# Splitting a 64-row second product over two halves of the output partitions in the first expert layer

## The chip, the cores and the metric

The kernel runs on one core of one Trainium2 chip. The metric is the device time of one execution in microseconds, and the median of several executions is compared. Besides that one execution was profiled: its trace gives every instruction of the engines with its start and duration. The engines are TensorE (PE for its matmuls, PEld for its weight loads), VectorE (DVE), ScalarE (ACT), GpSimd (POOL) and SyncE (SP), which only issues transfers here. A "q" behind an engine's name (ACTq) marks an entry of its sequencer, such as the issue of a transfer.

## The reference

A block of two transformer layers over x of shape (2, 1024, 256), all in 32-bit floats: cross-attention, then a layer with causal attention and a first expert layer, then a second cross-attention and a second expert layer. The part that is changed lies in the first expert layer. Each of 2048 tokens picks two of 8 experts; each expert takes at most 320 rows of 256 numbers, and each row passes two products with a relu between them:

```python
xe = xf[tok]                                            # 8 x 320 x 256
h = jax.nn.relu(jnp.einsum('ecd,edf->ecf', xe, w1))     # 8 x 320 x 512
ye = jnp.einsum('ecf,efd->ecd', h, w2) * gates[..., None]   # 8 x 320 x 256
```

(In the kernel `x` is normalised ahead of this, and the gates are applied later, when each token gathers its two rows of `ye`.)

## The kernel before

Each engine has its own program, written out by hand, and the engines wait for one another through counting semaphores. The stages follow one another: projections, causal attention (eight pairs of a batch row and a group of four heads), routing of the tokens to the experts, the first expert layer, the second cross-attention, the second expert layer. They share the on-chip memory, so a stage starts when its inputs are there and its space is free.

**The first expert layer.** Routed rows are scattered to `xe_dram` by GpSimd and loaded expert by expert by SyncE (`load_rows`), with the weights `W1E` (`load_w1e`) and `W2E` (`load_w2e`). Rows, weights and results have two buffers, `n` = 0 and 1, taken in turn. An expert's 320 rows are three blocks of 128, 128 and `TAIL` = 64 rows. TensorE's work for an expert is `rows_T` (6 transposes of the rows), `expert_h` (first product, 8 matmuls) and `expert_y` (second product, 12 matmuls); each of these 32-bit matmuls stands in the trace as two weight loads and two matmuls, so `expert_y` has 24 of each, 8 of them for the last 64 rows. They are interleaved over neighbouring experts by a loop: `expert_h(e + 1)`, `rows_T(e + 2)`, `expert_y(e)`; after the loop come `expert_h(7)`, `expert_y(6)` and `expert_y(7)`.

**The second product.** `expert_y(e)` waits for the relu of expert e (`me_hs`, made by VectorE in line 1236), for the copy of the result before (`me_ys`), and for its weights. The stationary operand is a block of `HTE`, the hidden rows transposed: 128 columns for the blocks of 128 rows, 64 for the last one. The moving operand is `W2E`, 256 columns. There are four steps f over the 512 hidden numbers, added up in the accumulator memory `ye_ps`. The last block writes partitions 0 to 63 only.

**The way out.** ScalarE copies the two full blocks (line 840, 128 partitions x 512) and the last block (line 841, 64 partitions x 256) to the buffer `YEB`, counts `me_ys`, and issues two stores to `ye_dram` (lines 830 and 831), each of which adds 16 to `me_out` when it lands. Before it copies expert e it waits until all stores of the experts before have landed (line 839). After the last expert, GpSimd waits for all of `me_out` (line 676) and gathers two rows for each token (line 682), from which VectorE builds the input of the second cross-attention. SyncE waits for the same count and then loads `WQ1` and `WO1` (lines 551 to 553).

**Another place that matters to the reading.** In the causal attention, `weighted` (line 1559) makes the four heads' products with stationary operands of 32 columns, each of which writes a strip of 32 partitions of its own:

```python
for h in range(GH):
    last = nc.tensor.matmul(PS[VW * h:VW * (h + 1), 6, q0:CW], VS[:, n, j, h, :], PB[:, k % 2, h, q0:CW],
                            start=(j == 0), stop=(j == CT * (c + 1) - 1))
```

In the second expert layer, `h5` (line 1889) makes 32 matmuls for a block in a row, each with 128 stationary and 128 moving columns in 32-bit floats.

Of the kernel before, what the change touches and what calls it, by code (L numbers as in the profile page):

```python
# [34 lines left out]
def build_program(nc, x_in, ctxT_in, const_f_in, const_b_in, rope_in,  # L35
# [6 lines left out]
    ALU, ACT, AX = mybir.AluOpType, mybir.ActivationFunctionType, mybir.AxisListType  # L42
    ds = bass.ds

    P = 128
    B, S, D = x_in.shape
# [17 lines left out]
    E = 8  # L64
# [4 lines left out]
    FC0 = F0 // P  # L69
    CAP = 320  # L70
# [11 lines left out]
    with ctx:  # L82
# [3 lines left out]
        def sem(name):  # L86
            return ctx.enter_context(nc.semaphore(name))
# [6 lines left out]
        ye_dram = nc.dram_tensor("ye_dram", (SLOTS0 + 1, D), f32, kind="Internal").ap()  # L94
# [123 lines left out]
        for i in range(NK):  # L218
            w = (i % CT + 1) * P
# [18 lines left out]
        def share():  # L238

            cost = [nh * w for _, _, nh, _, w, _ in UNITS]  # L240
            width = [CW - q0_of(c, j) for c, j in STAGES]
            rate = sum(cost) / sum(width)
            cut, done, u = [], 0, 0
            for k in list(range(MSTG, NSTG)) + list(range(MSTG)):
                if k == 0:
                    lead = u
                done, u0 = done + width[k] * rate, u
                while u < NU and sum(cost[:u]) + cost[u] / 2 <= done:
                    u += 1
                cut.append((u0, u))  # L250
            assert u == NU
            return cut[NSTG - MSTG:] + cut[:NSTG - MSTG], lead
# [44 lines left out]
        HTE = c3r((2, FC0, CAP))  # L297
        assert c3.at <= BUFS * GH * S // 2
        W1E = c3r((2, KC, F0))
        W2E = c3r((2, FC0, D))  # L300
        YEB = c3r((2, 3, D))
        TAIL = CAP - 2 * P
        ld_5 = sem("ld_last_experts")
        ld_3, ld_w1e, ld_w2e, ld_xe = (sem("ld_phase3"),) + tuple([sem(f"ld_{w}{n}") for n in range(2)] for w in ("w1e", "w2e", "xe"))
        (p3_yT, p3_yTs, p3_o, p3_h, p3_ms, p3_r, p3_xc, p3_xT, p3_xTs, p3_lg, p3_lgs) = (
# [14 lines left out]
        ye_ps = PS[:, 6:8, :].rearrange("p a (t d) -> p (a t) d", t=2)  # L320
# [96 lines left out]
        FIRST = 1  # L417
# [11 lines left out]
        def _(sp):  # L429
# [82 lines left out]
            def load_rows(e, n):  # L512
                sp.dma_start(XEB[:, n, 0:2], xe_dram[ds(e * CAP, 2 * P)].rearrange("(a p) d -> p a d", p=P)).then_inc(ld_xe[n], 16)
                sp.dma_start(XEB[0:TAIL, n, 2], xe_dram[ds(e * CAP + 2 * P, TAIL)]).then_inc(ld_xe[n], 16)

# [32 lines left out]
            sp.wait_ge(p3_lg, NCH)  # L548
            sp.wait_ge(p3_lgs, NCH)
            sp.wait_ge(me_y, E)  # L550
            sp.wait_ge(me_out, 32 * E + FIRST)
            for a, b in ((WQ1, wq1_in), (WO1, wo1_in)):
                sp.dma_start(a, b).then_inc(ld_4, 16)
            sp.wait_ge(s_gath, 16 * 2 * CT * 2)
# [38 lines left out]
        def _(pool):  # L593
# [79 lines left out]
                                                 in_=XF[:, t, :], in_offset=None, bounds_check=SLOTS0 - 1,  # L673
                                                 oob_is_err=False).then_inc(s_scat, 16)

            pool.wait_ge(me_out, 32 * E + FIRST)
            pool.wait_ge(s_fill, 16 * NFILL)

            def gather(c):
# [40 lines left out]
            for j in range(NT1):  # L720
                n = j % 2
# [6 lines left out]
        def _(act):  # L728
# [99 lines left out]

            def send_rows(e, n):
                act.dma_start(ye_dram[ds(e * CAP, 2 * P)].rearrange("(a p) d -> p a d", p=P), YEB[:, n, 0:2]).then_inc(me_out, 16)  # L830
                act.dma_start(ye_dram[ds(e * CAP + 2 * P, TAIL)], YEB[0:TAIL, n, 2]).then_inc(me_out, 16)

            def evac_xT(e, n):
                act.wait_ge(me_xT, e + 1)
# [1 line left out]

            def expert_rows(e, n):
                act.wait_ge(me_y, e + 1)
                act.wait_ge(me_out, 32 * e + FIRST)
                nc.scalar.activation(YEB[:, n, 0:2], ye_ps[:, 0:2], ACT.Copy)  # L840
                nc.scalar.activation(YEB[0:TAIL, n, 2], ye_ps[0:TAIL, 2], ACT.Copy).then_inc(me_ys, 1)
                act.wait_ge(me_ys, e + 1 + FIRST)
                send_rows(e, n)

# [7 lines left out]
            with act.Fori(0, E // 2 - 1) as it:  # L852
                for n in range(2):
                    evac_xT(2 * it + n + 2, n)
                    expert_rows(2 * it + n, n)
            expert_rows(E - 2, 0)
            expert_rows(E - 1, 1)

            act.wait_ge(me_ys, E + FIRST)
# [556 lines left out]
        def _(pe):  # L1416
# [4 lines left out]
            for m in range(KC):  # L1421
                for k in range(KC):
                    last = nc.tensor.matmul(PS[:, m, 0:B * LK], wk0[:, k, m * P:(m + 1) * P], ctxT[:, k, :],
                                            start=(k == 0), stop=(k == KC - 1))
                last.then_inc(pre_k, 1)
            pe.wait_ge(ld_w, 16 * 4)
            for b in range(B):
                for k in range(KC):
                    last = nc.tensor.matmul(PS[0:LK, 5 + b, 0:D], ctxT[:, k, b * LK:(b + 1) * LK], wv0[:, k, :],
                                            start=(k == 0), stop=(k == KC - 1))  # L1430
            last.then_inc(pre_k, 1)
            pe.wait_ge(pre_ks, KC)
            for m in range(KC):
                for k in range(KC):
                    nc.tensor.matmul(PS[:, 2 + m, 0:B * LK], wq0T[:, k, m * P:(m + 1) * P], KT0[:, k, :],
                                     start=(k == 0), stop=(k == KC - 1))
            for k in range(KC):
                last = nc.tensor.matmul(PS[0:1, 4, 0:B * LK], bq0[:, k:k + 1], KT0[:, k, :], start=(k == 0), stop=(k == KC - 1))
# [242 lines left out]
            with pe.Fori(0, BITS // BSTEP) as i:  # L1681
                pe.wait_ge(rt_ge, i + 1)
                for t in range(NT):
                    last = nc.tensor.matmul(ncand_ps.rearrange("p j e -> p (j e)"), ones_b, REACH[:, t].rearrange("p j e -> p (j e)"),
                                            start=(t == 0), stop=(t == NT - 1))
# [9 lines left out]
            for m in range(KC):  # L1695
                for k in range(KC):
                    last = nc.tensor.matmul(PS[:, 6 + m, 0:B * LK], WK1[:, k, m * P:(m + 1) * P], CT1[:, k, :], start=(k == 0), stop=(k == KC - 1))
                last.then_inc(k4_k, 1)
            for b in range(B):
                for k in range(KC):  # L1700
                    last = nc.tensor.matmul(PS[0:LK, 4 + b, 0:D], CT1[:, k, b * LK:(b + 1) * LK], WV1[:, k, :], start=(k == 0), stop=(k == KC - 1))
# [5 lines left out]
            def rows_T(e, n, count, first=False):  # L1707
                pe.wait_ge(ld_xe[n], 32 * count)
                if not first:
                    pe.wait_ge(me_xTs, e)  # L1710
                for t, w in ((0, P), (1, P), (2, TAIL)):
                    for k in range(KC):
# [13 lines left out]
            def expert_y(e, n, count):  # L1726
                pe.wait_ge(me_hs, e + 1)
                pe.wait_ge(me_ys, e + FIRST)
                pe.wait_ge(ld_w2e[n], 16 * count)
                for t, w in ((0, P), (1, P), (2, TAIL)):  # L1730
                    for f in range(FC0):
                        last = nc.tensor.matmul(ye_ps[0:w, t, :], HTE[:, n, f, t * P:t * P + w], W2E[:, n, f, :], start=(f == 0), stop=(f == FC0 - 1))  # L1732
                last.then_inc(me_y, 1)

            pe.wait_ge(rt_idx, 1)
# [4 lines left out]
            with pe.Fori(0, E // 2 - 1) as it:  # L1740
                for n in range(2):
                    e = 2 * it + n
                    expert_h(e + 1, 1 - n, it + 1 + n)
                    rows_T(e + 2, n, it + 2)
                    expert_y(e, n, it + 1)
            expert_h(E - 1, 1, E // 2)
            expert_y(E - 2, 0, E // 2)
            expert_y(E - 1, 1, E // 2)

            pe.wait_ge(ld_4, 16 * 2)  # L1750
# [250 lines left out]
```

## Time and profile before

| what | value |
|---|---|
| median of 3 executions | 1145.76 us |
| lowest and highest | 1142.88 and 1147.81 us |
| profiled execution, its own time | 1147.55 us |
| its span, first to last instruction | 1145.7 us |
| mean granted TensorE clock | 0.84 of full |
| PE busy, PEld busy | 860.3 us (75%), 585.4 us (51%) |
| DVE, ACT, POOL busy | 554.9, 316.3, 198.3 us |

The span is what the trace shows; the execution's own time is 1.9 us longer than its span. Busy shares are averages over all stages and say little on one of them. The granted clock is given as a share of 2.4 GHz: 1.00 is 2.4 GHz and 0.50 is 1.2 GHz. Start times in the rows below are us from the span's start.

### The profile page before, as it was taken

The page shows a single profiled execution, that of the slowest core. Times are in us where ns is not written, and L with a number is a line of the kernel's source. Part 1 is how long each engine was busy: PE and PEld are TensorE (multiplying, and loading weights), DVE is VectorE, ACT ScalarE, POOL GpSimd, SP SyncE. Part 2 cuts the span into 40 slices and gives each one's busy share as a digit, 9 for nine tenths or more (in the row PEclk, how much of TensorE's full clock was granted, in tenths as well). Part 3 has the DMA queues.
Part 4 walks back from the last instruction along what each step waited for, and adds up shares of the span by engine and source line. Part 5 has one row for each costly group of instructions (what it writes and reads, how often), then busy time and mean ns, then how long its engine had stood idle before and what let it go on. Part 6 is the DMA issues. An engine that isn't in the chain of part 4 may idle for free. (4 is left out here: it accounts for less than half of the span.)

```text
span 1145.7 us, 15585 instructions
## 1 busy us (share of the span) xinstructions
PE 860.3 (75%) x5277; PEld 585.4 (51%) x5278; DVE 554.9 (48%) x1378; ACT 316.3 (28%) x431; POOL 198.3 (17%) x168
## 2 busy tenths in 40 slices
PE   5788779889789889764220999069999733999995
PEld 4455323434344343454220676047787623999995
DVE  3576667677567774334550111244874430444442
ACT  2132313445345446310000111023333202333330
POOL 0055640000000000000055000334410023111111
PEclk8677758999889999975555999688999766999998
DMA  5012546110110100360012352251100045111110
GB/s 192 1 37 74 190 146 248 57 40 19 57 57 4 54 1 16 129 272 0 1 42 78 119 169 80 66 184 37 38 1 1 1 142 219 41 51 52 52 50 15
DMA packets 59133, 86.90 MB, mean 76 GB/s; under 512 B 10307, under 2 KB 45641, under 8 KB 57287
## 3 DMA queue, kind: packets, MB, share of 16 engines
q1 hardware_dynamic: 49799, 69.29, 18.2%
q0 software_dynamic: 5456, 13.16, 3.5%
q10 hardware_dynamic: 3824, 3.70, 1.0%
q8 instruction: 37, 0.61, 0.2%
q14 instruction: 17, 0.14, 0.0%
HBM read 59.15 MB, written 29.13 MB: 77 GB/s over the span
## 5 line engine op out<-in xcount | busy, mean ns | idle before, releaser
L1038 DVE TENSOR_REDUCE REG<-PS 128x1 f32<-128x512 f32 (+3 forms) x304 | 190.0, 659 | 78.0 <-PE PS L1534 61.3
L810 ACT ACTIVATE REG<-PS 128x1024 f32<-128x1024 f32 (+1 forms) x192 | 145.7, 808 | 174.6 <-PE PS L1549 134.2
L1531 PE MATMUL PS<-XB,REG 96*128 96x512 bf16 (+3 forms) x384 | 121.1, 362 | 37.4 <-DVE REG L1038 28.8
L1531 PEld LDWEIGHTS PS<-XB,REG 96*128 96x128 bf16 x384 | 39.5, 103 | 126.9 <-DVE REG L1038 104.3
L1546 PE MATMUL PS<-REG,XB 99*128 99x512 bf16 (+3 forms) x384 | 95.4, 339 | 4.8 <-DMA REG<-REG 4.2
L1380 DVE TENSOR_SCALAR XF<-PS,XB 128x128 f32<-128x128 f32 x184 | 49.7, 343 | 99.9 <-PE PS L1889 99.9
L1889 PEld LDWEIGHTS PS<-XF,ROWS 128*128 128x128 f32 x736 | 87.1, 195 | 2.8 <-issue 1.7
L1889 PE MATMUL PS<-XF,ROWS 128*128 128x128 f32 x736 | 87.5, 278 | 1.1 <-ACT XF L900 1.1
L1897 PE MATMUL PS<-REG,XF 128*128 x368 | 83.3, 379 | 0.8 <-DVE XB L1392 0.8
L1559 PE MATMUL PS<-REG 128*32 128x512 f32 (+3 forms) x768 | 83.6, 508 | 0.0
L1897 PEld LDWEIGHTS PS<-REG,XF 128*128 128x128 f32 x368 | 68.1, 190 | 9.5 <-issue 1.2
L1236 DVE TENSOR_SCALAR REG<-PS 128x1280 f32<-128x1280 f32 x8 | 11.9, 1492 | 104.0 <-PE PS L1723 104.0
L1546 PEld LDWEIGHTS PS<-REG,XB 99*128 99x128 bf16 x384 | 37.5, 101 | 41.3 <-ACT REG L810 13.7
L905 ACT ACTIVATE ROWS<-REG 128x2048 f32 x23 | 44.0, 1911 | 47.2 <-DMA xs_dram<-ROWS,XB 34.6
L1534 PE MATMUL PS<-CB 128*128 128x128 bf16 x256 | 54.8, 240 | 0.0
L682 POOL DMA_INDIRECT REG<-ye_dram,REG x32 | 33.0, 1031 | 108.8 <-DMA ye_dram<-REG 99.7
L1549 PE MATMUL PS<-CB 128*128 128x128 bf16 x256 | 51.1, 228 | 0.0
L723 POOL DMA_INDIRECT out_dram<-XB,XF x23 | 22.5, 978 | 155.0 <-DVE XB L1392 155.0
L1779 PE MATMUL PS<-XB,REG 128*128 128x308 f32 (+2 forms) x128 | 40.8, 466 | 6.8 <-DVE XB L1297 4.5
L1827 PEld LDWEIGHTS PS<-XB,XF 128*128 128x128 f32 x320 | 43.6, 204 | 4.4 <-issue 0.8
L1732 PE MATMUL PS<-REG 128*128 128x256 f32 (+1 forms) x192 | 44.6, 385 | 1.0 <-issue 1.0
L1827 PE MATMUL PS<-XB,XF 128*128 128x34 f32 (+1 forms) x320 | 44.8, 283 | 0.0
(249 smaller groups left out, 1264.5 us busy)
## 6 DMA issues: line engine op xcount, KB each, us to landing
REG<-w_dram SPq DMA_DIRECT2D x16, 1024.0 KB, 11.5
qk_dram<-REG SPq DMA_DIRECT2D x48, 128.0 KB, 1.9
xs_dram<-REG SPq DMA_DIRECT2D x5, 1040.0 KB
REG<-w1e_dram SPq DMA_DIRECT2D x8, 512.0 KB, 3.5
REG<-w2e_dram SPq DMA_DIRECT2D x8, 512.0 KB, 3.6
REG<-qk_dram SPq DMA_DIRECT2D x8, 384.0 KB
XB<-qk_dram SPq DMA_DIRECT2D x8, 384.0 KB
XF<-xs_dram SPq DMA_DIRECT2D x23, 132.0 KB, 2.1
```

What stands on the lines that cost most here:

```text
L810: nc.scalar.activation(PB[:, k % 2, 2 * pair:2 * pair + 2, q0:CW], s_ps[pair][:, :, q0:CW], ACT.Exp, scale=0.25).then_inc(s_sfree, 1)
L1038: last = nc.vector.reduce_max(MXP[:, h0:h0 + nh, i, int(not masked)], src, AX.X)
L1380: last = nc.vector.tensor_scalar(HT5[:, n, f, :], hT5_ps[n][:, f, :], B1C[:, ds(e * FC1 + f, 1)], 0.0, ALU.add, ALU.max)
L1531: last = nc.tensor.matmul(dst, QT[0:QROWS, n, h0 + h, i * P:(i + 1) * P], KT[0:QROWS, n, h0 + h, k0:k0 + w], start=True, stop=not masked)
L1534: last = nc.tensor.matmul(dst[:, w - P:w], identb, mask_q, start=False, stop=True)
L1546: last = nc.tensor.matmul(dst, KT[0:AROWS, n, hh, j * P:(j + 1) * P], QT[0:AROWS, n, hh, c * CW + q0:(c + 1) * CW], start=True, stop=not m ...
L1549: last = nc.tensor.matmul(dst[:, 0:P], identb, mask_k, start=False, stop=True)
L1559: last = nc.tensor.matmul(PS[VW * h:VW * (h + 1), 6, q0:CW], VS[:, n, j, h, :], PB[:, k % 2, h, q0:CW], start=(j == 0), stop=(j == CT * (c ...
L1732: last = nc.tensor.matmul(ye_ps[0:w, t, :], HTE[:, n, f, t * P:t * P + w], W2E[:, n, f, :], start=(f == 0), stop=(f == FC0 - 1))
L1827: last = nc.tensor.matmul(o4f_ps[:, h0 * HW:h1 * HW], PT4[:, j, :], VBD[:, c // CPB, j, 0:h1 - h0, :].rearrange("p h n -> p (h n)"), start ...
L1889: last = nc.tensor.matmul(hT5_ps[n][:, f, :], W1C[n][:, k, f * P:(f + 1) * P], XT5[:, n, k, :], start=(k == 0), stop=(k == KC - 1))
L1897: last = nc.tensor.matmul(y5_ps, HT5[:, n, f, :], W2S[:, ds(at, 1), f, :].squeeze(1), start=(f == 0), stop=(f == FC1 - 1))
```

## The change

The last 64 rows' product is split by the columns of `W2E`. For each step f there are two matmuls in place of one, both with the same 64 stationary columns: one multiplies the first 128 columns of `W2E` and writes partitions 0 to 63, the other multiplies the last 128 columns and writes partitions 64 to 127. The result then stands in 128 partitions x 128 columns where it stood in 64 x 256. ScalarE copies it in that shape, and two stores of 64 rows x 512 bytes put the halves back beside each other in `ye_dram`, so there are three stores for an expert. The counts that are waited for on `me_out` go from 32 to 48 an expert.

```diff
+        DH = D // 2
+        STORES = 3
...
-            sp.wait_ge(me_out, 32 * E + FIRST)
+            sp.wait_ge(me_out, 16 * STORES * E + FIRST)
...
-            pool.wait_ge(me_out, 32 * E + FIRST)
+            pool.wait_ge(me_out, 16 * STORES * E + FIRST)
...
-                act.dma_start(ye_dram[ds(e * CAP + 2 * P, TAIL)], YEB[0:TAIL, n, 2]).then_inc(me_out, 16)
+                for a in range(2):
+                    act.dma_start(ye_dram[ds(e * CAP + 2 * P, TAIL), a * DH:(a + 1) * DH],
+                                  YEB[a * TAIL:(a + 1) * TAIL, n, 2, 0:DH]).then_inc(me_out, 16)
...
-                act.wait_ge(me_out, 32 * e + FIRST)
+                act.wait_ge(me_out, 16 * STORES * e + FIRST)
                 nc.scalar.activation(YEB[:, n, 0:2], ye_ps[:, 0:2], ACT.Copy)
-                nc.scalar.activation(YEB[0:TAIL, n, 2], ye_ps[0:TAIL, 2], ACT.Copy).then_inc(me_ys, 1)
+                nc.scalar.activation(YEB[:, n, 2, 0:DH], ye_ps[:, 2, 0:DH], ACT.Copy).then_inc(me_ys, 1)
...
-                for t, w in ((0, P), (1, P), (2, TAIL)):
+                for t in range(2):
                     for f in range(FC0):
-                        last = nc.tensor.matmul(ye_ps[0:w, t, :], HTE[:, n, f, t * P:t * P + w], W2E[:, n, f, :], start=(f == 0), stop=(f == FC0 - 1))
+                        nc.tensor.matmul(ye_ps[:, t, :], HTE[:, n, f, t * P:(t + 1) * P], W2E[:, n, f, :], start=(f == 0), stop=(f == FC0 - 1))
+
+                for f in range(FC0):
+                    for a in range(2):
+                        last = nc.tensor.matmul(ye_ps[a * TAIL:(a + 1) * TAIL, 2, 0:DH], HTE[:, n, f, 2 * P:CAP], W2E[:, n, f, a * DH:(a + 1) * DH],
+                                                start=(f == 0), stop=(f == FC0 - 1))
                 last.then_inc(me_y, 1)
```

## Rows read from the trace of the kernel before

**Rows 1.** Busy us by stretch: PE, PEld, DVE, ACT, POOL, clock, DMA share, GB/s

```profile
core 0: us, PE busy (x) PEld busy (x) DVE busy (x) ACT busy (x) POOL busy (x), PEclk, DMA share, GB/s
643.00:653.00 10.00, 10.00 (x42) 7.13 (x42) 0.88 (x1) 1.56 (x3) 0.00 (x0) 1.00 0.50 163
...
693.00:703.00 10.00, 10.00 (x45) 7.11 (x44) 1.49 (x1) 1.38 (x3) 0.00 (x0) 1.00 0.24 78
```

**Rows 2.** Waits from 627 to 723 us: who <- whom, total us, times, longest

```profile
POOL REG L682 <- DMA ye_dram<-REG: 99.7, 1, 99.7
...
PE PS L1732 <- issue: 1.0, 1, 1.0
...
PE PS L1723 <- DVE REG L1236: 1.0, 1, 1.0
PE PS L1723 <- ACT REG L835: 0.8, 1, 0.8
```

**Rows 3.** Timeline of one expert, 655 to 667 us: start, length, engine, line, count

```profile
654.67 4.62 PE L1732 MATMUL PS<-REG 128*128 128x256 f32 x20
654.89 2.13 PEld L1732 LDWEIGHTS PS<-REG 128*128 128x128 f32 x10
657.36 1.49 PEld L1732 LDWEIGHTS PS<-REG 128*64 128x64 f32 x8 [0.33 <-issue]
659.23 4.07 PEld L1723 LDWEIGHTS PS<-REG 128*128 128x128 f32 x16 [0.39 <-issue]
```

**Rows 4.** Groups by line and shape, 627 to 723 us: busy us, mean ns, idle

```profile
L1732 PEld LDWEIGHTS PS<-REG 128*128 128x128 f32 x128 | 23.7, 190 | 4.9 <-issue 1.4
...
L1732 PEld LDWEIGHTS PS<-REG 128*64 128x64 f32 x64 | 8.1, 136 | 6.4 <-issue 2.7
```

**Rows 5.** Timeline, the first and the second matmul of 64 columns near 657.4 us

```profile
657.36 0.43 PE L1732 MATMUL PS<-REG 128*64 128x256 f32 x1
...
657.62 0.38 PE L1732 MATMUL PS<-REG 128*64 128x256 f32 x1
```

**Rows 6.** Timeline of a block of the second expert layer, 1021 to 1026 us

```profile
1021.57 3.73 PE L1889 MATMUL PS<-XF,ROWS 128*128 128x128 f32 x32
1025.14 0.38 PE L1877 MATMUL PS<-CF,XF 128*128 128x128 f32 x2
```

**Rows 7.** Timeline, four strips of 32 columns, 128 moving columns, near 187.8 us

```profile
187.82 0.16 PEld L1559 LDWEIGHTS PS<-REG 128*32 128x32 f32 x8 [0.27 <-issue]
...
187.95 0.29 PE L1559 MATMUL PS<-REG 128*32 128x128 f32 x4
```

**Rows 8.** Timeline, the same with 384 moving columns, near 304.2 us

```profile
304.24 0.53 PE L1559 MATMUL PS<-REG 128*32 128x384 f32 x4
...
304.59 0.51 PE L1559 MATMUL PS<-REG 128*32 128x384 f32 x4
```

**Rows 9.** Timeline of the stage's end, 706 to 723 us

```profile
718.63 0.60 ACT L840 ACTIVATE REG<-PS 128x512 f32<-128x512 f32 x1 [5.70 <-PE PS L1732]
719.12 0.36 ACT L841 ACTIVATE REG<-PS 64x256 f32<-64x256 f32 x1
719.52 0.40 ACTq L830 DMA_DIRECT2D ye_dram<-REG  x1
719.95 0.50 ACTq L831 DMA_DIRECT2D ye_dram<-REG  x1
...
722.80 1.07 POOL L682 DMA_INDIRECT REG<-ye_dram,REG  x1 [99.66 <-DMA ye_dram<-REG]
```

**Rows 10.** Groups of ScalarE over the whole span: the nearest shape of 128x128

```profile
L827 ACT ACTIVATE REG<-REG 128x128 f32<-128x128 f32 x1 | 0.3, 309 | 4.5 <-DVE REG L1168 4.5
```

**Rows 11.** Transfers issued from 627 to 723 us: KB each, median us to landing

```profile
REG<-w2e_dram SPq DMA_DIRECT2D x6, 512.0 KB, 3.6
```

**Rows 12.** Issues of line 831, from the view of that line

```profile
DMA to landing us min/median/max: 2.0/3.3/4.0
```

**Rows 13.** Waits from 723 to 800 us, the stage that follows

```profile
DVE ROWS L1254 <- DMA REG<-ye_dram,REG: 27.3, 1, 27.3
```

More of the change, by code:

```diff
@@ L302, in build_program @@
         TAIL = CAP - 2 * P
+        DH = D // 2
+        STORES = 3
+        assert 2 * TAIL == P
         ld_5 = sem("ld_last_experts")
```

## The prediction, made before the change was run

> **What bounds the kernel now.** I read the busy time by stretches first, since the shares over the whole span mix stages. In the first expert layer TensorE's matmul row is busy 10.00 of 10.00 us in each of six stretches from 643 to 703 us, at granted clock 1.00, which is 2.4 GHz; VectorE and ScalarE work at most 1.6 us in each (first and last of the six in [rows 1]). The waits of this stretch agree: TensorE waits 1.0 us for one relu and 0.8 us for one copy of the transposes, both while the stage starts up, and 1.0 us once where the last two second products follow each other (the row says issue; its sequencer stands there at the wait for the copies, `me_ys`); the one long wait is GpSimd's, 99.7 us for the landing of `ye_dram` [rows 2]. So TensorE's queue sets how long the stage takes, and the last store's landing releases what follows. Of the next stage I looked at the waits alone: VectorE waits 27.3 us for the gather from `ye_dram` [rows 13]. A microsecond saved on TensorE for one expert is therefore a microsecond of the end, unless something else comes in its way, and eight experts count.
>
> **What the last 64 rows cost.** In the timeline of one expert the first weight load of 64 columns starts at 657.36 and the next product's first load at 659.23: 1.87 us for 8 matmuls [rows 3]. Undisturbed, a matmul with 256 moving columns follows the one before after 0.216 us: ten loads of the full blocks take 2.13 us, the last of them 0.19 [rows 3, 4], and (2.13 - 0.19) / 9 = 0.216. Eight are 1.72 us, so 0.15 us of the 1.87 is the price of going into and out of the 64-column shape. The first matmul takes 0.26 us to the second instead of 0.216 [rows 5], so about 0.05 of it is a first load that nothing covers, and about 0.1 is left for leaving. The kernel before pays these already, and the change doesn't add another such pair.
>
> **What the change makes of it.** Sixteen matmuls with 128 moving columns replace eight with 256. The question is whether the two that write different halves run at the same time. The kernel has the same form elsewhere: four matmuls one behind the other, 32-bit, each with 32 stationary columns and a strip of partitions of its own. There, eight loads are started within one 0.16 us stretch at 187.82, and the second four matmuls start together at 187.95, that is 0.13 us after the first [rows 7]. With 384 moving columns it is 304.59 - 304.24 = 0.35 us [rows 8]. Four such matmuls in a row would take four times the step of one, so the strips do run beside each other, and each has its own moving data, as in the change. The difference of 0.22 us for 256 columns is the 0.216 of one matmul alone; what is over, 0.02 us, doesn't grow with the columns and is paid once for a round (the first load of 32 columns).
>
> For the step I take the nearest row with 128 moving columns that run on and on: 32 matmuls of 128 x 128 from 1021.57 to 1025.14, 0.112 us each [rows 6]. There each also loads 128 stationary columns; the two halves load 64 each. Each half then has 8 steps (four f, two passes): 8 x 0.112 = 0.89, plus the 0.15 of going in and out, 1.04 us instead of 1.87. That saves 0.83 us an expert, **6.6 us** for eight. Bounds: at best half of 0.216 a step, 0.108, saves 0.86 an expert, 6.9 us; if the 0.02 of the strips' round were paid in every step, 0.13 a step, it is 0.68 an expert, 5.5 us.
>
> **The copies.** 128 x 512 takes 0.60 us and 64 x 256 takes 0.36 [rows 9], so an element more in each partition costs 0.9 ns, and 128 fewer are 0.12 us less; the one copy-like row of 128 x 128 took 0.31 us, 0.05 less, with another function and another source [rows 10]. I take 0.08. It counts twice: ahead of the last product, where TensorE idles 1.0 us for the copies [rows 2], and after it. Ahead of the other six the copies lie beside TensorE's next first product. Together **-0.16 us** (-0.1 to -0.24).
>
> **The third store.** ScalarE issues the stores one by one: the second starts 0.43 us after the first and takes 0.50 to issue [rows 9]. A third starts about 0.03 behind it, so the last landing comes **0.53 us** later. In the turns of the loop this lies beside some 10 us of TensorE's work. At the end it is on the path: GpSimd gathers at 722.80, after the landing, and SyncE's two weight loads, which wait for the same count, move with it but are wanted later. Lower bound 0, if the large first store lands last anyhow. Upper bound 2.5: the second store landed 2.0 us after its issue at best, 4.0 at most [rows 12], and rows of half the length may bring the longer.
>
> **What gets nearer.** A turn, one relu or about 10 us [rows 1], gets shorter by 0.83 us. Weights land 3.6 us after their issue [rows 11] and are issued more than a turn ahead of their use; the relu (1.49 us in a stretch [rows 1]) lies beside transposes and second product, over 5 us. ScalarE's copies wait for the stores of the expert before: those are issued within some 2 us after its own copies began, land at most 4.0 later [rows 12], and the next copies are a turn away. None is late by 0.83 us less, nor by a third store's 0.53.
>
> **Sum.** -6.6 - 0.16 + 0.53 = -6.3 us. The profiled execution took 1147.55 us and would take 1141.3. The median shown is 1.8 below it: **1139.5 us**, 0.55% less. With the bounds, -7.1 to -3.1; single executions of before differ by 0.2% to either side, and the mean clock of 0.84 against 1.00 in this stage says that other stages run at both of its levels, so I give this case 1136.8 to 1143.0.
>
> **Rivals.**
> *The loads lie in the open.* Two halves share the 128 rows of the array, and a load might not run beside the other half's matmul. Each step then pays the 0.05 that the first one pays now [rows 5]: 0.89 + 7 x 0.05 + 0.15 = 1.39 us, 0.48 saved an expert, 3.9 in all, with copies and store 3.5: **1142.2**. Against it: eight loads within 0.16 us while the strips' matmuls begin [rows 7]; loads of 64 columns, 0.136 us long, are hidden in steps of 0.216 today [rows 4]. Chance 0.08.
> The Trainium skill, TensorE: Matmul & The Clock Gate, Part 3: Packing small matmuls — row/col tiling, says that a weight load runs beside a matmul in flight only if it goes to another group of rows, and two column halves use the same rows; by that rule this rival is the forecast, at 1142.2. The strips' rows, where all four use the same 128 rows, don't bear it out.
> *The halves run one after the other.* 16 x 0.112 + 0.15 = 1.94 us, 0.07 more an expert, 0.5 in all, with copies and store +0.9: **1146.7**, no change that can be told. Against it the strips again; for it, that theirs are 32 wide and no row shows two of 64. Chance 0.07.
> *Every change of half drains the array.* Leaving the 64-column shape costs about 0.1 us. If each of the 15 changes of half in a stretch cost 0.09 on top of halves in turn, the stretch would take 1.94 + 1.35 = 3.29 us, 1.4 more, 11.4 in all: **1157.5**. It decides, to over 0.5% slower, from 0.04 us a change. Against it: four strips change three times in a round and the whole round pays 0.02. Chance 0.05.
> The Trainium skill, TensorEngine Tiling (Array Packing), Key Properties, says that a change of the tiling mode drains the engine and a change of the tile alone doesn't; the trace agrees on the first with the 0.1 us at leaving, and by the rule this rival falls.
> *The saved time waits elsewhere*, so that the stage ends when it did: **1146.1**, with the third store's cost alone. No wait in [rows 2] is near enough. Chance 0.03.
>
> **How the numbers follow.** The forecast has 0.77. Within 0.5%, about what a measurement of this kernel can tell from no change, reaches down to 1140.0, just above my 1139.5, so its chance splits: about 0.5 faster, 0.27 within. The within-case takes the loads, the halves in turn and the waiting too, 0.18: 0.45. Slower has 0.05. 1136.8 to 1143.0 holds nearly all of the forecast and most of the first rival, 0.8.
>
> **What would show it.** In the timeline the stretch from the first 64-column load to the next 128-column one is 1.04 us (1.39, 1.94 or 3.3 by the rivals), with matmuls of the two halves starting in pairs every 0.11 us. Gather starts about 6.3 us earlier against the stage's first matmul, third issue 0.5 us behind the second, second copy 0.25 to 0.31 us. I am wrong if the pairs don't overlap, if the store's landing grows by microseconds, or if TensorE's row shows new gaps between products.

## The result, and the profile after

The changed kernel took 1138.26 us in the median of 8 executions (1136.45 to 1145.17), the kernel before 1144.01 beside it (8 executions, 1141.83 to 1150.33). The ratio is **0.9939, with a 95% interval of 0.9914 to 0.9963**: 0.6% faster. (The ratio and its interval are an estimate over all executions and not the quotient of the two medians; these are 5.75 us or 0.50% apart, which the interval holds.) In a second comparison, experiment 8, it was 0.9936 (0.9911 to 0.9962). The forecast was 1139.5 us in 1136.8 to 1143.0, 0.55% less.

First the stretch in question. Timeline of one expert after the change, engine, line and count:

```profile
654.72 0.85 PEld L1741 LDWEIGHTS PS<-REG 128*64 128x64 f32 x16 [0.33 <-issue]
654.72 1.09 PE L1741 MATMUL PS<-REG 128*64 128x128 f32 x16
655.74 0.30 PEld L1728 LDWEIGHTS PS<-REG 128*128 128x128 f32 x2 [0.17 <-issue]
```

From the first 64-column load to the next product's first load it is 655.74 - 654.72 = 1.02 us; before it was 1.87 [rows 3]. There are sixteen matmuls where eight stood, and the sixteen take little more than half the time. That they run in pairs is seen where the timeline is cut finely, at 664.50 to 664.62 us:

```profile
664.29 0.38 PE L1737 MATMUL PS<-REG 128*128 128x256 f32 x1
664.60 0.33 PE L1741 MATMUL PS<-REG 128*64 128x128 f32 x2
```

Two matmuls of the changed line have begun within 0.01 us of each other, before the second pass of either (each 32-bit matmul is two passes, a load and a matmul each). The groups by line and shape, 600 to 723 us (busy us, mean ns), answer to [rows 4]:

```profile
L1741 PE MATMUL PS<-REG 128*64 128x128 f32 x128 | 8.8, 279 | 0.0
...
L1741 PEld LDWEIGHTS PS<-REG 128*64 128x64 f32 x128 | 6.8, 136 | 2.6 <-issue 2.6
...
L846 ACT ACTIVATE REG<-PS 128x128 f32<-128x128 f32 x8 | 2.2, 272 | 0.0
```

A load of 64 columns takes 136 ns as before, though there are twice as many. The last block's copy takes 272 ns against 0.36 us [rows 9].

TensorE has no new gap in this stage. Busy us in two stretches after (PE, PEld, DVE, ACT, POOL, clock, DMA share, GB/s), beside [rows 1]:

```profile
643.00:653.00 10.00, 10.00 (x56) 7.56 (x55) 1.49 (x1) 1.47 (x3) 0.00 (x0) 1.00 0.51 175
...
683.00:693.00 10.00, 10.00 (x56) 7.58 (x55) 1.49 (x1) 1.47 (x3) 0.00 (x0) 1.00 0.27 87
```

The row is as full as before at the same granted clock of 1.00, and 56 matmuls pass through it in 10 us where 42 to 45 did. The waits, 600 to 723 us, beside [rows 2]:

```profile
POOL REG L685 <- DMA ye_dram<-REG: 93.4, 1, 93.4
...
PE PS L1728 <- DVE REG L1241: 1.0, 1, 1.0
PE PS L1737 <- issue: 0.9, 1, 0.9
PE PS L1728 <- ACT REG L840: 0.8, 1, 0.8
```

TensorE's three short waits stand as they did, the one for the copies 0.1 us shorter; GpSimd waits 6.3 us less for the landing. The end of the stage, 708 to 716 us, beside [rows 9]:

```profile
709.99 0.60 ACT L845 ACTIVATE REG<-PS 128x512 f32<-128x512 f32 x1 [4.86 <-PE PS L1741]
710.48 0.27 ACT L846 ACTIVATE REG<-PS 128x128 f32<-128x128 f32 x1
710.78 0.40 ACTq L833 DMA_DIRECT2D ye_dram<-REG  x1
711.21 1.16 ACTq L835 DMA_DIRECT2D ye_dram<-REG  x2
...
714.54 1.07 POOL L685 DMA_INDIRECT REG<-ye_dram,REG  x1 [93.36 <-DMA ye_dram<-REG]
```

The two half stores take 1.16 us to issue in a row where one took 0.50, and the gather starts 714.54 - 710.75 = 3.79 us after the last copy; before it was 722.80 - 719.48 = 3.32.

In sum, from the first matmul of the first `expert_y` to the gather: 722.80 - 642.98 = 79.82 us before, 714.54 - 641.19 = 73.35 after, **6.47 us less**. Of it, TensorE's part (first to last second product) went from 75.61 to 68.75, -6.86; the copies -0.09; the landing +0.47.

The spans differ by more, 1145.7 against 1137.1. The other 2.1 us are not the change: they are what is left of larger differences in the stages around it. Busy us of the causal attention, ahead of it and with the same instructions, first of before:

```profile
136.04:469.02 332.98, 286.04 (x2117) 123.22 (x2115) 220.48 (x450) 150.70 (x198) 21.82 (x18) 0.91 0.20 65
```

and of after:

```profile
137.64:464.12 326.48, 280.63 (x2117) 120.97 (x2115) 219.91 (x450) 150.49 (x198) 21.81 (x18) 0.93 0.20 66
```

The same 2117 matmuls took 6.5 us less in the one profile, at a mean granted clock of 0.93 in place of 0.91. The start came 1.6 us later (136.04 against 137.64), and from the attention's end to the first `expert_y` it took 177.07 us in place of 173.96, 3.1 more, so that 1.8 us are left; 0.35 come from behind the gather. In the ten profiles of this study (before, after and eight experiments) this stage takes 326.0 to 333.0 us whatever the kernel, near 326, 329.5 or 332.5. So each stage is compared with itself below, and the whole time only over many executions.

### The profile page after: what moved, and what is told of

Same layout as the page of the kernel before. It is cut to its first block and busy times, and to the rows that moved or that the text cites. A ratio compares the mean times of both kernels' runs of the same rounds, so it can differ in the third digit from the quotient of the medians.

```text
span 1137.1 us, 15733 instructions
## 1 busy us (share of the span) xinstructions
PE 850.4 (75%) x5341; PEld 584.1 (51%) x5342; DVE 554.2 (49%) x1378; ACT 315.3 (28%) x431; POOL 198.3 (17%) x168
## 5 line engine op out<-in xcount | busy, mean ns | idle before, releaser
L1536 PE MATMUL PS<-XB,REG 96*128 96x512 bf16 (+3 forms) x384 | 118.7, 356 | 36.4 <-DVE REG L1043 29.0
L675 POOL DMA_INDIRECT xe_dram<-XF,REG x32 | 31.5, 983 | 74.3 <-DVEq L1219 64.9
```

The source lines that it names most:

```text
L1536: last = nc.tensor.matmul(dst, QT[0:QROWS, n, h0 + h, i * P:(i + 1) * P], KT[0:QROWS, n, h0 + h, k0:k0 + w], start=True, stop=not masked)
```

## The experiments

All ratios are to the kernel before on the same chip: 12 executions of each experiment against 35 of before (8 against 8 in the row of the changed kernel). "Stretch" is the time from the first 64-column load of an expert to the next 128-column load; "second products" is the time from the first matmul of the first `expert_y` to the end of the last; "landing" is from the end of the last copy to the start of the gather. The stretches come from the unrounded starts; two starts as shown, each rounded, can differ from them by 0.01 us. The ratio is the estimate named above: by medians it is 0.9972 in row 5, 0.9988 in row 7 and 0.9934 in row 8, so it doesn't rank rows 4 to 8 among themselves.

| kernel | stretch | second products | landing | ratio (95% interval) |
|---|---|---|---|---|
| before | 1.87 | 75.61 | 3.32 | 1 |
| changed | 1.02 | 68.75 | 3.79 | 0.9939 (0.9914 to 0.9963) |
| 1: one half after the other | 1.51 | 72.64 | 3.79 | 0.9985 (0.9956 to 1.0014) |
| 2: both in the same half | 1.89 | 75.77 | 3.31 | 0.9992 (0.9962 to 1.0023) |
| 3: three stores alone | 1.87 | 75.61 | 3.79 | 0.9998 (0.9966 to 1.0030) |
| 4: halves in one store | 1.02 | 68.75 | 4.73 | 0.9957 (0.9922 to 0.9991) |
| 5: one half left out | 1.02 | 68.69 | 3.79 | 0.9945 (0.9919 to 0.9971) |
| 6: two f in turn | 1.07 | 69.15 | 3.79 | 0.9942 (0.9919 to 0.9965) |
| 7: last store by SyncE | 1.02 | 68.75 | 3.65 | 0.9962 (0.9936 to 0.9989) |
| 8: changed, again | 1.02 | 68.75 | 3.78 | 0.9936 (0.9911 to 0.9962) |

### 1. One half after the other

```diff
-                for f in range(FC0):
-                    for a in range(2):
+                for a in range(2):
+                    for f in range(FC0):
                         last = nc.tensor.matmul(ye_ps[a * TAIL:(a + 1) * TAIL, 2, 0:DH], HTE[:, n, f, 2 * P:CAP], W2E[:, n, f, a * DH:(a + 1) * DH],
```

> The changed kernel with the two loops of the last 64 rows exchanged: all four f for the first half, then all four for the second. Same matmuls, copies and stores. Theory of the prediction, in its strong form (each half of the array has its own queue and TensorE passes over a matmul that has to wait): the halves still overlap, the stretch of 64-column matmuls stays near 1.02 us, and the time near 0.994 of before. Rival (only neighbours in the program overlap, since matmuls start in program order): the two chains of eight run one after the other, 16 x 0.109 + 0.15 = 1.9 us a stretch, and the time comes back to before, plus 0.4 us for the third store: 1.000.

Neither came out. The timeline, 657 to 661 us:

```profile
658.68 1.34 PEld L1741 LDWEIGHTS PS<-REG 128*64 128x64 f32 x16 [0.33 <-issue]
658.69 1.58 PE L1741 MATMUL PS<-REG 128*64 128x128 f32 x16
660.20 0.84 PEld L1728 LDWEIGHTS PS<-REG 128*128 128x128 f32 x4 [0.17 <-issue]
```

1.51 us lies between 1.02 and 1.9. Cut finely, first up to 659.17 and then up to 659.20, it shows when the second half joins:

```profile
658.69 0.65 PE L1741 MATMUL PS<-REG 128*64 128x128 f32 x4
...
658.69 0.82 PE L1741 MATMUL PS<-REG 128*64 128x128 f32 x6
```

Four matmuls have started by 659.17, and then two at once, at 659.17 and 659.18. The trace doesn't name the half. Eight of the sixteen starts stand where those of a single half stand in experiment 5, and the other eight begin at 659.18; so the two are taken as the fifth of the first half and the first of the second half. At that moment three of the first half's eight were still waiting. So a matmul of the other half does pass over waiting ones, but not over all: not while seven, six, five or four wait, and when three do. The time, 0.9985, is in line with 0.36 us an expert saved in place of 0.85, though its interval holds no change too.

### 2. Both in the same half

```diff
-                for t, w in ((0, P), (1, P), (2, TAIL)):
+                for t in range(2):
                     for f in range(FC0):
-                        last = nc.tensor.matmul(ye_ps[0:w, t, :], HTE[:, n, f, t * P:t * P + w], W2E[:, n, f, :], start=(f == 0), stop=(f == FC0 - 1))
+                        nc.tensor.matmul(ye_ps[:, t, :], HTE[:, n, f, t * P:(t + 1) * P], W2E[:, n, f, :], start=(f == 0), stop=(f == FC0 - 1))
+
+                for a in range(2):
+                    for f in range(FC0):
+                        last = nc.tensor.matmul(ye_ps[0:TAIL, 2, a * D // 2:(a + 1) * D // 2], HTE[:, n, f, 2 * P:CAP],
+                                                W2E[:, n, f, a * D // 2:(a + 1) * D // 2], start=(f == 0), stop=(f == FC0 - 1))
```

> The kernel before with the moving operand of the last 64 rows cut in two (first 128 columns with four f, then the last 128), both halves written to partitions 0 to 63, as before; copies and stores as before. It has the changed kernel's 16 weight loads and 16 matmuls, but nothing that could run side by side. Theory (the gain is the overlap of two halves of the array): the stretch is 16 x 0.109 + 0.15 = 1.9 us, 0.03 more than before, and the time 1.000 of before. Rival (the gain is in the shape of the instructions, 128 moving columns in place of 256): the stretch gets shorter here too, toward 1.0 us, and the time toward 0.994.

Timeline, 656 to 661 us:

```profile
657.34 1.72 PEld L1736 LDWEIGHTS PS<-REG 128*64 128x64 f32 x16 [0.33 <-issue]
657.35 1.96 PE L1736 MATMUL PS<-REG 128*64 128x128 f32 x16
659.24 1.91 PEld L1723 LDWEIGHTS PS<-REG 128*128 128x128 f32 x8 [0.17 <-issue]
```

Sixteen loads and matmuls of the changed kernel's shape take 1.89 us when they go to one half. Its only difference from experiment 1 on TensorE is where in `ye_ps` the second eight write (partitions 0 to 63 again, in other columns, in place of 64 to 127), and that is worth 1.89 - 1.51 = 0.38 us. The gain is the overlap of the halves; the shape of the instructions gives none.

### 3. Three stores alone

```diff
-                act.dma_start(ye_dram[ds(e * CAP + 2 * P, TAIL)], YEB[0:TAIL, n, 2]).then_inc(me_out, 16)
+                for a in range(2):
+                    act.dma_start(ye_dram[ds(e * CAP + 2 * P, TAIL), a * D // 2:(a + 1) * D // 2],
+                                  YEB[0:TAIL, n, 2, a * D // 2:(a + 1) * D // 2]).then_inc(me_out, 16)
...
```

Not shown here: the three waits for `me_out` count 48 an expert in place of 32.

> The kernel before with only the second store cut in two by columns (64 rows x 512 bytes twice, from the same 64 partitions); matmuls and copies as before. Theory: the third issue puts the last landing 0.5 us later, so the gather starts 3.3 + 0.5 = 3.8 us after the last copy instead of 3.3 us, and nothing else moves: +0.5 us, 1.0004 of before, which the time alone can't tell. Rival (the shorter rows land later in themselves): the landing of the last store, 2.0 us after its issue before, takes 3 to 4 us, and the gather starts 5 to 6 us after the copy.

The end of the stage, 715 to 722 us, and then the landings of the half stores from the view of their line:

```profile
716.95 0.36 ACT L843 ACTIVATE REG<-PS 64x256 f32<-64x256 f32 x1
717.35 0.40 ACTq L830 DMA_DIRECT2D ye_dram<-REG  x1
717.78 1.16 ACTq L832 DMA_DIRECT2D ye_dram<-REG  x2
...
721.11 1.07 POOL L682 DMA_INDIRECT REG<-ye_dram,REG  x1 [100.16 <-DMA ye_dram<-REG]
```

```profile
DMA to landing us min/median/max: 1.9/3.0/3.8
```

The landing takes 3.79 us, 0.47 more, and the second products take 75.61 as before. The half rows land in 1.9 to 3.8 us, not later than the whole ones in [rows 12]. So the price of the third store is 0.47 us, paid once, at the end, and the last landing follows the third issue. Whether it is the place in ScalarE's row of issues that costs is the question of experiment 7.

### 4. The halves in one store

```diff
-        STORES = 3
+        STORES = 2
...
-                for a in range(2):
-                    act.dma_start(ye_dram[ds(e * CAP + 2 * P, TAIL), a * DH:(a + 1) * DH],
-                                  YEB[a * TAIL:(a + 1) * TAIL, n, 2, 0:DH]).then_inc(me_out, 16)
+                act.dma_start(ye_dram[ds(e * CAP + 2 * P, TAIL)].rearrange("p (a d) -> a p d", a=2), YEB[:, n, 2, 0:DH]).then_inc(me_out, 16)
```

> The changed kernel with the two half stores written as one transfer with both halves in its pattern (128 partitions x 512 bytes), so two stores for an expert. Theory: the gather starts 0.5 us sooner after the last copy than in the changed kernel, 3.3 us as before the change, and the time is 0.4 to 0.5 us under the changed kernel's: 0.9935 of before. Rival (it is the number of 512-byte rows that costs, not the issue): the gather still starts 3.8 us after the copy.

Theory and rival both missed: the gather starts 4.73 us after the last copy, 0.94 later than in the changed kernel. Busy shares at the end of the stage, with the large store in the first stretch and this one alone in the other two (the last two columns are DMA share and GB/s):

```profile
715.00:716.20 1.20, 0.00 (x0) 0.00 (x0) 0.00 (x0) 0.00 (x0) 0.00 (x0) 1.00 0.69 222
716.20:717.00 0.80, 0.00 (x0) 0.00 (x0) 0.00 (x0) 0.00 (x0) 0.00 (x0) 0.84 0.13 36
717.00:717.70 0.70, 0.00 (x0) 0.00 (x0) 0.00 (x0) 0.00 (x0) 0.00 (x0) 0.50 0.14 43
```

While it runs the 16 DMA engines are 0.13 to 0.14 busy; two of sixteen would be 0.125. So the transfer, whose pattern has the two halves outermost, went through about two engines and took 1.5 us. The Trainium skill, DMA: Bandwidth & Descriptors, Why a DMA increments its semaphore by 16 and not by 1, says that the number of engines is the largest up to 16 that divides the outermost sizes of both patterns, which is 2 here; the share agrees. No run here had the same bytes with another outermost size, so this cause rests on the share and the page.

### 5. One half left out

The second half's matmuls are left out, which is a tenth of the expert layer's output (the expectation puts the fraction too small): partitions 64 to 127 keep what stood there.

```diff
-                    for a in range(2):
+                    for a in range(1):
```

> The changed kernel without the second half: the last 64 rows are multiplied with the first 128 columns of the second weights only, and partitions 64 to 127 keep what stood there, so a quarter of a tenth of the layer's output is left out. Eight weight loads and eight matmuls in place of sixteen; copies and stores unchanged. Theory (the second half runs beside the first and costs nothing): the stretch stays at 1.0 us, and the time equals the changed kernel's, beside which it runs here, within 0.1 us in the trace from the first second product to the gather. Rival (each half takes its time): the stretch falls to 0.5 to 0.6 us and this part of the trace is 3 to 4 us shorter than in the changed kernel.

Timeline, 652 to 655 us:

```profile
653.02 0.85 PEld L1741 LDWEIGHTS PS<-REG 128*64 128x64 f32 x8 [0.33 <-issue]
653.02 1.09 PE L1741 MATMUL PS<-REG 128*64 128x128 f32 x8
654.04 1.10 PEld L1728 LDWEIGHTS PS<-REG 128*128 128x128 f32 x5 [0.17 <-issue]
```

Half the matmuls, the same 1.02 us, and the second products 0.06 us shorter in all, about eight times the 7 ns by which the second half starts behind the first. The other half is free.

### 6. Two f in turn

```diff
-                for f in range(FC0):
-                    for a in range(2):
+                for f, a in ((f, a) for g in range(0, FC0, 2) for a in range(2) for f in (g, g + 1)):
```

> The changed kernel with two f of the first half, then two f of the second, and so on: in the program four matmuls of one half stand ahead of the first of the other. With all four f in turn (eight matmuls ahead) the other half began beside the fifth matmul of the first, with three still waiting. Theory (TensorE passes over up to three waiting matmuls): here one runs and three wait when the other half's first comes, so it starts beside the first, the halves overlap nearly fully, and the stretch is 1.0 to 1.2 us, the time 0.994 to 0.996 of before. Rival (it passes over one at most, and the exchanged loops were slow for another reason): the second half starts 0.2 us or more later in each turn, and the stretch is 1.4 to 1.5 us, 0.997 of before.

Timeline, 657 to 660 us:

```profile
658.00 0.90 PEld L1740 LDWEIGHTS PS<-REG 128*64 128x64 f32 x16 [0.33 <-issue]
658.00 1.14 PE L1740 MATMUL PS<-REG 128*64 128x128 f32 x16
659.07 1.10 PEld L1728 LDWEIGHTS PS<-REG 128*128 128x128 f32 x5 [0.17 <-issue]
```

1.07 us: with one running and three waiting ahead of it, the other half's first matmul starts 0.01 us behind the first half's. The 0.05 us over 1.02 fit the same picture: with the next four of the first half ahead of it, the second half's fifth load starts 0.49 us into the stretch, as the first half's fifth matmul starts, so that again three wait, and nothing covers it. Together with experiment 1 this puts the number that can be passed over at three, for these 32-bit matmuls. It also fits the strips in the attention, where, with two passes a matmul, the fourth strip's first has three second passes ahead of it that wait [rows 7].

### 7. The last store by SyncE

```diff
+            sp.wait_ge(me_ys, E + FIRST)
+            sp.dma_start(ye_dram[ds((E - 1) * CAP + 2 * P, TAIL), DH:D], YEB[TAIL:P, 1, 2, 0:DH]).then_inc(me_out, 16)
             sp.wait_ge(me_out, 16 * STORES * E + FIRST)
...
-                for a in range(2):
+                for a in range(1 if isinstance(e, int) and e == E - 1 else 2):
```

> The changed kernel with the last store of the last expert issued by SyncE, which is idle there, in place of ScalarE as its third. Theory (the third store costs its place in ScalarE's row of issues, 0.5 us): the gather starts 3.3 us after the last copy, as before the change, not 3.8; the time is 0.5 us less than the changed kernel's, which the trace can show and the time can't. Rival (three transfers land later than two whoever issues them): the gather still starts 3.8 us after the copy.

The end of the stage, 709 to 714.5 us:

```profile
709.96 0.40 ACTq L835 DMA_DIRECT2D ye_dram<-REG  x1
710.02 0.53 SPq L555 DMA_DIRECT2D ye_dram<-REG  x1
710.39 0.50 ACTq L837 DMA_DIRECT2D ye_dram<-REG  x1
...
713.59 1.07 POOL L687 DMA_INDIRECT REG<-ye_dram,REG  x1 [93.30 <-DMA ye_dram<-REG]
```

The last issue starts 0.43 us after the first in place of 0.96, but the gather starts only 0.13 us sooner (3.65 against 3.79). Most of what was won in the issue comes back as a later landing. The issues with KB each and median us to landing, first of this kernel, 709.9 to 713.2 us:

```profile
ye_dram<-REG ACTq DMA_DIRECT2D x1, 256.0 KB, 2.3
...
ye_dram<-REG SPq DMA_DIRECT2D x1, 32.0 KB, 2.4
ye_dram<-REG ACTq DMA_DIRECT2D x1, 32.0 KB, 2.3
```

and of the changed kernel, 710.7 to 714 us:

```profile
ye_dram<-REG ACTq DMA_DIRECT2D x1, 256.0 KB, 2.2
...
ye_dram<-REG ACTq DMA_DIRECT2D x2, 32.0 KB, 1.9
```

In the changed kernel each half store lands 1.9 us after its issue, so there the place in ScalarE's row does set the end. With that place gone, 0.34 of the 0.47 us stay all the same, as all three transfers land later; the rival is the nearer of the two. What these transfers share was not taken apart. The time, 0.9962, can't be told from the changed kernel's.

### 8. The changed kernel again

> The changed kernel as it is, again, on the chip of these runs, so that they can be compared with it: 0.994 of before if the first comparison (0.9939) was not luck; a stretch of 1.02 us, and 73.3 us from the first second product to the gather, against 79.8 before. Rival (part of the 0.61% was chance, and the change is worth less than the 6.5 us that the trace shows): 0.997 or more.

0.9936, second products 68.75 us, 73.35 us from the first of them to the gather: as before. The gain was not luck.

None of the variants beat the changed kernel.

## Why the prediction was right

- **TensorE sets the stage, and a microsecond there is one of the end: shown.** Its row stayed at 10.00 of 10.00 with a quarter to a third more matmuls in it, and after the gather the two profiles keep their distance: from the gather's start to the first matmul of the second expert layer it is 241.9 us before and 241.5 after. That the two agree so closely is partly chance: in the eight profiles of the experiments this distance takes 241.2 to 244.2 us, so it is the time over many executions that bears the second half of the statement out.
- **The halves overlap: shown**, by pairs in the trace and by experiments 2 and 5 in both directions. The strips were the right row to read.
- **The size of a step**: 0.112 us was taken; it is 0.109 (from the first matmul's second pass at 664.76 to the next at 664.87), close to half of 0.216. With the 0.15 of going in and out unchanged this gives 1.02 in place of 1.04 us, 0.85 in place of 0.83 saved: -6.8 in place of -6.6.
- **The copies**: 272 ns, 0.09 us less each, between the two bounds (0.05 and 0.12); taken was 0.08.
- **The third store**: +0.47, taken was +0.53; experiment 3 has it alone. The reason given, its place in the row of issues, sets the end in the changed kernel, but taking the place away gives back only 0.13 us (experiment 7); why 0.34 stay is open. The upper bound of 2.5 us was far too wide: in experiment 3 rows of half the length land no later.
- **The sum**: -6.47 us in the trace, forecast -6.3. Over whole executions the ratio stands for 7.0 us of 1144 and the medians for 5.75; the interval of the ratio, 4.2 to 9.8 us, holds all of these.
- **The rivals**: loads in the open (1.39 us), halves in turn (1.94) and a drain at each change (3.3) are told apart by the stretch alone; it is 1.02. The Trainium skill's rule that a weight load runs beside a matmul only in another group of rows (TensorE: Matmul & The Clock Gate, Part 3: Packing small matmuls — row/col tiling) doesn't hold for the column halves here: 16 loads of 136 ns, 2.18 us in all, lie in a stretch of 1.02 us. Halves in turn is what experiment 2 shows when there is one half: 1.89 us. The last rival's 1146.1 counts the copies' 0.16 as well as the third store, which it names alone; with the store alone it would be 1146.3.
- **What was thin**: the spread. I put it down to other stages at both clock levels without naming one. The attention alone moves by 7 us from one profiled execution to the next, as much as the change is worth, so a single pair of executions could have shown either sign.

## What to carry to other kernels

In this kernel a product with 64 stationary columns left room for a second one beside it: splitting the moving side over both halves of the output partitions made the second half free, 1.87 to 1.02 us. Put the matmuls of the two halves next to each other: with eight of one half ahead of the other, more than half of the gain was gone. Look for the precedent in the same trace, and compare stages and not spans where a stage with a changing clock swings by as much as the gain.

## What was not expected of the hardware

- TensorE starts a matmul for another half of the array ahead of up to three that wait in program order (experiments 1 and 6), not of four.
- A store of 128 rows of 512 bytes with a size of 2 outermost kept the DMA engines 0.13 to 0.14 busy and ended the stage 0.94 us later than two stores of 64 rows (experiment 4).
- Issuing a transfer from a second queue brought the last issue 0.53 us forward but the gather only 0.13; the three transfers took 2.3 to 2.4 us to land in place of 1.9 to 2.2 (experiment 7).
